# Gate logits carried as eight extra columns of the attention output product, a shorter route lag and a reordered opening, in a gated cross-attention and expert kernel

## Chip, cores and metric

One core of one Trainium2 chip. The metric is the device time of one execution in microseconds.

## What is computed

The inputs are x and a context of the same shape, 128 sequences of 64 tokens with 128 features, in float32. Cut to what matters:

```python
def reference(x, ctx, g_xattn, g_ffn, Wq, bq, Wk, bk, Wv, bv, Wo, bo, w_red, wg, W1, b1, W2, b2):
    # layer norms without scale or shift
    a = attention(layernorm(x) @ Wq + bq, ctx @ Wk + bk, ctx @ Wv + bv, heads=16)   # head size 8, softmax over 64 keys
    x = x + tanh(g_xattn[0]) * (a @ Wo + bo)
    y = layernorm(x)                                                                # 8192 tokens
    logits = (y @ w_red) @ (wg / norm(wg)).T                                        # 8 experts, reduced to 16 features
    gates = softmax(logits); e = argmax(gates); score = max(gates)
    o = gelu(y @ W1[e] + b1[e]) @ W2[e] + b2[e]                                     # hidden size 256
    return x + tanh(g_ffn[0]) * score * o
```

## The kernel before

The 8192 tokens are 64 units of 128 tokens (two sequences each), and four units make a chunk, of which there are 16. Each engine has a program of its own, written out by hand; the order on an engine is the order in the code, and semaphores join the engines.

**Attention part.** A counter k runs over slots, on every engine. In slot k TensorE does, in this order: the score products of unit k - 10 (`scores`, L957 and L962), the products that give the maxima of unit k - 4 (`peaks`, L972), and in one go the products with values and sums of unit k - 11 and the output product of unit k - 12 (`values`, L1036, L1044, L1051). Then comes one quarter of the preparation of chunk s = k // 4: in the first slot of a chunk the transposes of context and normed rows (L1096, L1104) and of the maxima (L1114), then keys (L1120), queries (L1125) and values (L1130). VectorE takes the maximum (L833), the reciprocal of the sums (L839), writes the residual row X (L844) and the normalized head outputs OT (L849). ScalarE does the exponential PT (L485) and the copies out of PSUM. GpSimd norms the next chunk (`norm`, L354), adds the bias row (L359), takes powers (L349, L365) and spreads the maxima (L421). SP issues all row loads, and the spreads of Kd and Qd as DMAs.

**Set-up.** Weights are permuted on VectorE (L586), the bias row tgbo (L616 to L618), the buffers Qd are cleared (L620), masks and the swapped output weights are made in slot 1 (`make_masks`, `make_wo`), gate weights in slots 2 and 5 (`gate_weights`, L652 to L665).

**Routing.** When the four residual units of a chunk are there, VectorE takes their statistics (L678), TensorE transposes them (`turn_gate`, L1069), ScalarE copies them (L516), TensorE multiplies by the combined gate weights wc (`logits`, L1081, in two halves) and ScalarE copies the logits to lg (L536). The units are routed in four groups of 16: `route_peak`, `route_pick`, `count` on TensorE, `route_count`, `route_place`, `route_gate`. Then GpSimd sends each unit's records (the residual row with mean, deviation, gate and token number) by an indirect DMA to the place of its expert in DRAM (`send`, L382); the table `sends` says how many, in which chunk, before and behind the norm.

**Expert part.** 71 tiles of 128 records. The first T1 = 40 are whole tiles that can be formed from groups 0 to 2; the last 31 wait for group 3, which is routed in the first tiles and whose 16 sends stand one after each of the output scatters 5 to 20. For a tile SP loads the records (`record`, L317) into one of NB = 10 buffers, VectorE norms them (L883), TensorE transposes (L1156), makes the hidden product (L1162) with the weights of an expert whose number is read into a register (L1193, four numbers at a time), ScalarE does the gelu (L562), TensorE transposes back (L1173) and makes the output product (L1184), VectorE adds the row (L898), and GpSimd scatters the result to the output (L447). A buffer is loaded again when its scatter has landed.

## Time and profile before

| | us |
|---|---|
| median of 3 runs | 512.17 |
| lowest and highest of them | 509.48, 512.26 |
| profiled execution, whole | 509.22 |
| its span, first to last instruction | 507.5 |
| busy TensorE (matmul), TensorE (weight load) | 400.5, 295.9 |
| busy VectorE, ScalarE, GpSimd | 312.6, 204.2, 272.7 |
| mean granted clock of TensorE | 0.919 of full speed |

Busy times are sums over the span; engines overlap, so they don't add up to it. Times named "at" are counted from the first instruction.

### The profile page before, as it was taken

Reading aid. Unit: us, or ns where it says so; the run is one execution under the profiler, and the core shown is the slowest. Engines: PE = TensorE matmul, PEld = TensorE weight load, DVE = VectorE, ACT = ScalarE, POOL = GpSimd, SP = SyncE. Lnnn points to the kernel's source line nnn. Section 1 sums busy time; section 2 is a strip of 40 time slices with the busy share of each in tenths; the row PEclk is TensorE's granted clock in tenths of the full one; section 3 lists DMA queues with packets and bytes.
Section 4 is the critical chain, followed back from the end, with each engine's and each line's share of the span. In section 5 each row is a group of like instructions: output and inputs, shape, how many; then the busy total and the mean of one; then the engine's idle time right before and its main releaser. Section 6 shows DMA issues by size and latency. Waiting matters only on the chain.

```text
span 507.5 us, 18493 instructions
## 1 busy us (share of the span) xinstructions
PE 400.5 (79%) x7462; PEld 295.9 (58%) x7462; DVE 312.6 (62%) x916; ACT 204.2 (40%) x408; POOL 272.7 (54%) x339
## 2 busy tenths in 40 slices
PE   1478898999999888899887876755876668888783
PEld 1244576667777665667653654444655557767672
DVE  3756787888899755889733665263653336546462
ACT  1134656655665545456532433113222213324230
POOL 5639255655665748645856015351566564654554
PEclk9999999999999989999988889595977779999897
DMA  4114433323331121220111000002132222222220
GB/s 110 52 62 120 116 75 98 100 76 92 93 98 56 51 83 66 69 79 34 47 37 57 25 3 26 30 31 71 56 97 80 73 75 73 83 73 76 74 60 19
DMA packets 45232, 34.21 MB, mean 67 GB/s; under 512 B 7736, under 2 KB 41019, under 8 KB 45147
## 3 DMA queue, kind: packets, MB, share of 16 engines
q1 hardware_dynamic: 39336, 23.69, 16.8%
q0 software_dynamic: 4352, 9.00, 4.8%
q8 instruction: 60, 0.98, 0.8%
q10 hardware_dynamic: 1460, 0.34, 0.3%
q14 instruction: 24, 0.20, 0.1%
HBM read 17.13 MB, written 10.04 MB: 54 GB/s over the span
## 4 chain that ended last, share of the span: by engine, by line
PE 50%; issue 29%; DVE 8%; ACT 4%; another core or an unknown queue 3%; SPq 2%; POOL 1%; DMA 1%; ACTq 0%; POOLq 0%; DVEq 0%
PE m L1184 8%; PE sc L1162 7%; PE pv L1036 5%; PE pv L1051 3%; PE sc L962 3%; PE pv L1044 3%; PE m L1125 3%; ACT PT L485 3%; PE sc L1156 3%; PE pv L1173 2%; PE m L1130 2%; PE sc L957 2%; PE m L1120 2%; PE m L1173 2%
## 5 line engine op out<-in xcount | busy, mean ns | idle before, releaser
L833 DVE TENSOR_REDUCE mx<-sc 128x16 f32<-128x1024 f32 x64 | 78.1, 1221 | 53.4 <-PE sc L972 31.9
L485 ACT ACTIVATE PT<-sc 128x1024 f32<-128x1024 f32 x64 | 65.6, 1025 | 107.9 <-issue 91.6
L447 POOL DMA_INDIRECT out<-fo,rr x71 | 69.4, 977 | 68.0 <-DVE fo L898 47.0
L839 DVE RECIPROCAL rec<-pv 128x128 f32<-128x128 f32 x64 | 61.1, 955 | 36.7 <-remote 22.3
L382 POOL DMA_INDIRECT records<-XR,pos x64 | 63.0, 984 | 18.1 <-issue 18.1
L421 POOL TENSOR_TENSOR MD<-mS,imask 128x512 bf16<-128x512 bf16 x16 | 16.7, 1041 | 83.4 <-ACT mS L532 83.4
L556 ACT ACTIVATE fxT<-sc 128x128 f32<-128x128 f32 x71 | 19.7, 277 | 87.6 <-PE sc L1156 32.4
L1036 PE MATMUL pv<-PT,kz 128*32 128x128 f32 x1024 | 48.7, 289 | 7.5 <-issue 4.7
L1184 PE MATMUL m<-w,fgT 128*128 x284 | 51.9, 309 | 0.0
L1044 PE MATMUL pv<-PT,V 128*32 128x64 f32 x2048 | 47.2, 226 | 5.6 <-issue 5.6
L354 POOL TENSOR_SCALAR xn<-XC,mv,rstd 128x128 f32<-128x128 f32 x64 | 50.4, 796 | 1.7
L1162 PE MATMUL sc<-w,fxT 128*128 x142 | 49.9, 438 | 1.1 <-ACT fxT L556 0.9
L898 DVE SCALAR_TENSOR_TENSOR fo<-m,rr 128x128 f32<-128x128 f32 x71 | 24.7, 348 | 39.8 <-PE m L1184 22.3
L1051 PE MATMUL pv<-wo,OT 128*32 128x128 f32 x1024 | 45.3, 283 | 4.0 <-issue 3.0
L1156 PE MATMUL sc<-ident,fx 128*128 128x128 f32 x71 | 23.1, 325 | 29.3 <-DVE fx L883 23.5
L1036 PEld LDWEIGHTS pv<-PT,kz 128*32 128x32 f32 x1024 | 27.4, 112 | 32.0 <-issue 25.6
L962 PE MATMUL sc<-Qd,kT 32*64 32x256 f32 x1024 | 45.3, 394 | 0.7 <-issue 0.3
L1044 PEld LDWEIGHTS pv<-PT,V 128*32 128x32 f32 x2048 | 40.8, 114 | 8.4 <-issue 8.3
L1184 PEld LDWEIGHTS m<-w,fgT 128*128 128x128 f32 x284 | 41.5, 210 | 1.2
L349 POOL TENSOR_TENSOR rstd<-ve,mhalf 128x4 f32<-128x4 f32 x16 | 16.5, 1034 | 34.9 <-DVE ve L607 34.7
L562 ACT ACTIVATE fg<-sc 128x256 f32<-128x256 f32 x71 | 27.2, 383 | 19.0 <-PE sc L1162 9.8
L1051 PEld LDWEIGHTS pv<-wo,OT 128*32 128x32 f32 x1024 | 28.8, 115 | 6.1 <-issue 4.9
(193 smaller groups left out, 747.6 us busy)
## 6 DMA issues: line engine op xcount, KB each, us to landing
rr<-records SPq DMA_DIRECT2D x71, 72.0 KB
XC<-in_x SPq DMA_DIRECT2D x16, 256.0 KB
C<-in_ctx SPq DMA_DIRECT2D x16, 256.0 KB, 3.6
Qd<-Qf SPq DMA_DIRECT2D x64, 64.0 KB
Kd<-kb SPq DMA_DIRECT2D x64, 32.0 KB
w<-in_L_ffn_W SPq DMA_DIRECT2D x16, 128.0 KB, 3.0
out<-fo,rr POOLq DMA_INDIRECT x71
w1l<-in_L_ffn_W SPq DMA_DIRECT2D x8, 128.0 KB, 3.7
```

The lines of the kernel that those rows point to most:

```text
L354: i = nc.gpsimd.tensor_scalar(xn[:, u, :], XC[c % 2][:, u, :], mv[:, u, 0:1], rstd[:, u:u + 1], ALU.subtract, ALU.mult)
L382: nc.gpsimd.indirect_dma_start(out=records, out_offset=bass.IndirectOffsetOnAxis(ap=pos[:, u:u + 1], axis=0), in_=XR[:, u, :], in_offset=N ...
L447: nc.gpsimd.indirect_dma_start(out=out_rows, out_offset=bass.IndirectOffsetOnAxis(ap=rr[q][:, R_ID:R_ID + 1].bitcast(U32), axis=0), in_=fo ...
L485: nc.scalar.activation(PT[n % 2][:, :, :].rearrange("p (t i) q -> p t (i q)", t=RT), sc[:, :, 256:512], ACT.Exp).then_inc(pt_ok, 1)
L833: nc.vector.tensor_reduce(mx[c % 2][:, :, HI * u:HI * u + HI], sc[:, :, 0:256].rearrange("p t (i k) -> p t i k", i=HI), AX_X, ALU.max).the ...
L839: nc.vector.reciprocal(rec[:, :], pv[:, P:2 * P]).then_inc(rec_ok, 1)
L962: m = nc.tensor.matmul(sc[o, t, 256:512].rearrange("p (i q) -> p i q", i=HI), kT[c % 3][r, tokens(n, b)], Qd[c % 3][r, :, tokens(n, b)], s ...
L1036: nc.tensor.matmul(pv[32 * t:32 * t + 32, P:2 * P], kz[:, 16 - 16 * hh:48 - 16 * hh], PT[n % 2][:, h:h + 2, :].rearrange("p g q -> p (g q) ...
L1044: last = nc.tensor.matmul(pv[32 * t:32 * t + 32, S * g:S * g + S], vf[:, at:at + 32], PT[n % 2][:, h, :], start=False, stop=(hh == 1), ski ...
L1051: last = nc.tensor.matmul(pv[32 * t:32 * t + 32, 2 * P:3 * P], OT[no % 2][:, at:at + 32], wo4[:, t // 2, g, :], start=(g == 0), stop=(g == ...
L1162: nc.tensor.matmul(o, fxT[p][:, :], w1[:, bass.ds(e_of[k], 1), :].rearrange("p o h -> p (o h)"), start=True, stop=True, skip_group_check=T ...
L1184: i = nc.tensor.matmul(o, fgT[p][:, m, :], w2[:, bass.ds(e, 1), m, :].rearrange("p o c -> p (o c)"), start=False, stop=(m == HH - 1), skip ...
```

## The change

The combined gate weights wc are applied to two things instead of the finished residual. The normed rows xT of a chunk are multiplied by wc while they lie in SBUF (`x_logits`, four products with 32 weight columns, one ScalarE copy, one transpose), and VectorE multiplies by the deviation std and writes the result to eight new columns of the record, D to DX. The output weights wo4 get eight columns (Wo times wc, made in set-up), so that the output product is 136 wide and the residual addition finishes row and logits together. The bias row's part is the constant clog. The transposes of the residual, their copy, the old logit products and the copies to lg go. The peak is found without the deviation, and `route_scale` multiplies by it later, for the gate only.

The groups are now 16, 16, 12, 8 and 12 units; T1 becomes 44. `peak_slot`, `pick_slot` and `count_slot` put the routing closer behind the attention, the last group is routed in slots 76 to 78, its 12 sends stand before the first output scatter, and 52 sends lie in the attention part. NB is 16. The expert number is read one at a time, behind the hidden product.

The opening: SP's order of loads, ScalarE permutes the weights, context and keys of chunk 0 before its queries, norms of chunks 0 and 1 on VectorE, three row buffers XC, and the set-up cut over slots 1 to 9. The diff, cut to its core:

```diff
-NB = 10
+NB = 16
-GROUPS = [(0, 16), (16, 32), (32, 48), (48, 64)]
+GROUPS = [(0, 16), (16, 32), (32, 44), (44, 52), (52, 64)]
-SLOTS = NU + LAGO + 2
+SLOTS = NU + LAGO + 3
+def late(g):
+    return GROUPS[g][1] + 17 >= NU
+def peak_slot(g):
+    return GROUPS[g][1] + (12 if late(g) else 14)
+def pick_slot(g):
+    return peak_slot(g) + (0 if late(g) else 1)
 def count_slot(g):
-    r = route_slot(g)
-    return r + 3 if r + 3 < CU * NC else r + 1
+    return GROUPS[g][1] + (13 if late(g) else 17)
...
-        sends = {10: (3, 3), 11: (3, 3), 12: (2, 2), 14: (3, 3), 15: (4, 6), 17: (0, 9), 18: (0, 7)}
+        sends = {9: (0, 4), 10: (3, 3), 11: (3, 3), 13: (0, 4), 14: (3, 3), 15: (2, 4), 16: (6, 6), 17: (4, 4)}
...
 SP:
             load_x(0)
             load_c(0)
             load_x(1)
+            (loads of bvc, bo, wred, wgs; were on ScalarE's queue)
             load_c(1)
+            load_x(2)
+            (load of bw)
...
-            for s in range(NC):
+            def next_loads(s):
                 if s + 2 < NC:
+                    sp.wait_ge(cT_ps, s + 1)
+                    load_c(s + 2)
+                if s + 3 < NC:
                     sp.wait_ge(xn_ok, s + 1)
                     sp.wait_ge(xb_ok, s + 1)
-                    load_x(s + 2)
-                    sp.wait_ge(cT_ps, s + 1)
-                    load_c(s + 2)
+                    load_x(s + 3)
...
 GpSimd:
             nc.gpsimd.memset(V[0][:, :, :, :], 0.0).then_inc(zero_p, 1)
-            norm(0)
+            deviation(0)
+            nc.gpsimd.memset(V[1][:, :, :, :], 0.0).then_inc(zero_p, 1)
+            deviation(1)
...
+            send(*GROUPS[LAST])
             for i in range(NT):
...
-                u = GROUPS[LAST][0] + i - SEND0
-                if GROUPS[LAST][0] <= u < NU:
-                    send(u, u + 1)
...
 VectorE:
+            def x_logits(c):
+                dve.wait_ge(xwt_ps, c + 1)
+                dve.wait_ge(mS_ok, c + 1)
+                dve.wait_ge(std_ok, c + 1)
+                nc.vector.tensor_tensor(XR[:, CU * c:CU * c + CU, D:DX],
+                                        m2[:, 2 * P:3 * P].rearrange("p (u r) -> p u r", u=CU)[:, :, 0:NE],
+                                        std[c % 3][:, :].rearrange("p (u o) -> p u o", o=1).to_broadcast([P, CU, NE]),
+                                        ALU.mult).then_inc(lgx_ok, 1)
...
             stat(0)
             stat_sum(0)
+            nc.vector.memset(Kd[1][:, :, :].bitcast(U32), 0).then_inc(zero_v, 1)
+            norm(0)
+            stat(1)
+            stat_sum(1)
...
+            nc.vector.memset(Qd[1][:, :, :], 0.0).then_inc(zero_v, 1)
+            norm(1)
...
-                    nc.vector.scalar_tensor_tensor(out=X[:, n, :], in0=pv[:, 2 * P:3 * P], scalar=tg[:, 0:1], in1=X[:, n, :],
+                    dve.wait_ge(lgx_ok, n // CU + 1)
+                    nc.vector.scalar_tensor_tensor(out=XR[:, n, 0:DX], in0=pv[:, 2 * P:2 * P + DX], scalar=tg[:, 0:1], in1=XR[:, n, 0:DX],
                                                    op0=ALU.mult, op1=ALU.add).then_inc(x1_ok, 1)
...
                 if k == 1:
                     make_masks()
+                if k == 2:
+                    bias_row()
                     make_wo()
-                if k == 2:
+                if k == 3:
                     gate_weights()
+                if k == 4:
+                    make_wo_end()
                 if k == 5:
+                    reduced_weights()
+                    nc.vector.memset(Qd[2][:, :, :], 0.0).then_inc(zero_v, 1)
+                if k == 6:
+                    turned_weights()
                     gate_weights_end()
...
 TensorE:
-                            last = nc.tensor.matmul(pv[32 * t:32 * t + 32, 2 * P:3 * P], OT[no % 2][:, at:at + 32],
+                            last = nc.tensor.matmul(pv[32 * t:32 * t + 32, 2 * P:2 * P + DX], OT[no % 2][:, at:at + 32],
                                                     wo4[:, t // 2, g, :], start=(g == 0), stop=(g == 1), skip_group_check=True)
...
+            def x_logits(c):
+                pe.wait_ge(xT_sb, c + 1)
+                pe.wait_ge(wc_ok, 1)
                 if c >= 1:
-                    pe.wait_ge(g_xT, c)
+                    pe.wait_ge(lgx_ok, c)
                 for u in range(CU):
+                    i = nc.tensor.matmul(m2[32 * u:32 * u + 32, P:2 * P], wc[:, :], xT[c % 2][:, P * u:P * u + P],
                                          start=True, stop=True, skip_group_check=True)
...
+            def f_expert(k):
+                e_of[k] = nc.values_load(eid[0:1, k:k + 1], (mybir.EngineType.PE,), min_val=0, max_val=NE - 1,
...
                 if 1 <= k <= NT:
                     f_hidden(k - 1)
+                if k < NT:
+                    f_expert(k)
```

## Rows read from the trace of the kernel before

**Rows 1.** The head of the page: the span.

```profile
span 507.5 us, 18493 instructions
```

**Rows 2.** Busy time by stretch; columns: stretch, length, engines, TensorE clock, DMA share, GB/s.

```profile
0.00:51.20 51.20, 28.32 (x145) 15.48 (x145) 29.29 (x90) 13.82 (x26) 31.36 (x65) 1.00 0.31 86
51.20:168.00 116.80, 109.94 (x3209) 81.23 (x3209) 97.35 (x261) 73.85 (x119) 60.59 (x73) 1.00 0.33 89
...
365.00:413.80 48.80, 32.22 (x160) 25.72 (x158) 19.38 (x69) 9.80 (x32) 29.86 (x32) 0.77 0.28 86
413.80:500.60 86.80, 72.92 (x480) 62.27 (x480) 48.61 (x144) 29.41 (x94) 48.68 (x50) 0.95 0.24 70
```

**Rows 3.** Order of time in the opening: start, duration, engine, line, operation.

```profile
9.29 3.14 POOL L354 TENSOR_SCALAR xn<-XC,mv,rstd 128x128 f32<-128x128 f32 x4
...
24.09 1.91 PE L1125 MATMUL m<-xT,wqp 128*128 128x512 f32 x2
...
30.96 1.23 DVE L833 TENSOR_REDUCE mx<-sc 128x16 f32<-128x1024 f32 x1 [2.26 <-PE sc L972]
```

**Rows 4.** Order of time on ScalarE: exponentials of slots 10, 21, 38 and 73.

```profile
51.23 1.02 ACT L485 ACTIVATE PT<-sc 128x1024 f32<-128x1024 f32 x1 [1.52 <-DVE mx L833]
...
91.80 1.02 ACT L485 ACTIVATE PT<-sc 128x1024 f32<-128x1024 f32 x1 [1.84 <-issue]
...
156.52 1.03 ACT L485 ACTIVATE PT<-sc 128x1024 f32<-128x1024 f32 x1 [1.29 <-issue]
...
329.56 1.02 ACT L485 ACTIVATE PT<-sc 128x1024 f32<-128x1024 f32 x1 [3.45 <-PE sc L962]
```

**Rows 5.** The chain that ended last, 112 to 117 us: start, us, what.

```profile
112.16 0.44 PE m L1069 x4
...
113.38 0.57 PE pv L1036 x16
...
114.40 0.44 PE pv L1051 x16
...
115.92 0.35 PE m L1081 x4
```

**Rows 6.** Order of time on VectorE: last residual, first norm, outputs 0, 5, 21, 70.

```profile
337.44 0.34 DVE L844 SCALAR_TENSOR_TENSOR XR<-pv,tg,XR 128x128 f32<-128x128 f32 x1
...
347.90 0.35 DVE L883 TENSOR_SCALAR fx<-rr 128x127 f32<-128x127 f32 x1 [8.53 <-DMA rr<-records]
...
354.76 0.35 DVE L898 SCALAR_TENSOR_TENSOR fo<-m,rr 128x128 f32<-128x128 f32 x1 [0.17 <-PE m L1184]
...
364.98 0.35 DVE L898 SCALAR_TENSOR_TENSOR fo<-m,rr 128x128 f32<-128x128 f32 x1
...
413.76 0.34 DVE L898 SCALAR_TENSOR_TENSOR fo<-m,rr 128x128 f32<-128x128 f32 x1
...
500.20 0.35 DVE L898 SCALAR_TENSOR_TENSOR fo<-m,rr 128x128 f32<-128x128 f32 x1 [0.52 <-PE m L1184]
```

**Rows 7.** The record sends alone (L382), by stretch; busy time and count of GpSimd.

```profile
156.50:329.60 173.10, 40.72 (x41) 0.91 0.15 48
```

**Rows 8.** Groups by line on GpSimd: count, busy, mean ns, idle time before.

```profile
L382 POOL DMA_INDIRECT records<-XR,pos x64 | 63.0, 984 | 18.1 <-issue 18.1
```

**Rows 9.** Order of time on GpSimd: the last send before the expert part.

```profile
342.96 0.96 POOL L382 DMA_INDIRECT records<-XR,pos  x1 [0.30 <-issue]
```

**Rows 10.** VectorE alone, stretches of statistics, peak and pick, place.

```profile
337.80:339.40 1.60, 1.47 (x9) 1.00 0.13 46
348.75:351.10 2.35, 2.18 (x10) 0.50 0.51 132
359.10:360.80 1.70, 1.56 (x8) 1.00 0.19 43
```

**Rows 11.** The loads of expert numbers (L1193): ns min/median/max, first and last start.

```profile
L1193 PEldq TENSOR_LOAD <-eid x18: 328/333/877, 342.1 to 489.5; - x18
```

**Rows 12.** Order of time on TensorE: a tile behind such a load.

```profile
440.96 0.33 PE L1156 MATMUL sc<-ident,fx 128*128 128x128 f32 x1 [0.56 <-issue]
```

More of the change, by code:

```diff
@@ L122, in gated_block @@
         X = XR[:, :, 0:D]
-        XC = [sb(f"XC{i}", [P, CU, D]) for i in range(2)]
+        XC = [sb(f"XC{i}", [P, CU, D]) for i in range(3)]
         C = [sb(f"C{i}", [P, CU, D]) for i in range(2)]
@@ L126, in gated_block @@
         ve, rstd = sb("ve", [P, CU]), sb("rstd", [P, CU])
+        std = [sb(f"std{i}", [P, CU]) for i in range(3)]
         gst, gmv = sb("gst", [P, CU, 6]), sb("gmv", [P, CU, 2])
@@ L129, in gated_block @@
         xn = sb("xn", [P, CU, D])
-        xT, cT, xgT = sb("xT", [P, CT]), sb("cT", [P, CT]), sb("xgT", [P, CT])
+        xT = [sb(f"xT{i}", [P, CT]) for i in range(2)]
+        cT, xwT = sb("cT", [P, CT]), sb("xwT", [P, P])
         Qf = sb("Qf", [P, CT])
@@ L173, in gated_block @@
         m0, m1, m2 = (pb(n, [P, 512]) for n in ("m0", "m1", "m2"))
-        x_in = [sem(f"x_in{i}") for i in range(2)]
+        x_in = [sem(f"x_in{i}") for i in range(3)]
         c_in = [sem(f"c_in{i}") for i in range(2)]
@@ L607, in stat_sum, with norm @@
                 nc.vector.tensor_scalar_add(ve[:, :], mv[:, :, 1], EPS).then_inc(ve_ok, 1)
+            def norm(c):
+                dve.wait_ge(rstd_ok, c + 1)
+                if c >= 1:
+                    dve.wait_ge(xT_ps, c)
+                for u in range(CU):
+                    i = nc.vector.tensor_scalar(xn[:, u, :], XC[c % 3][:, u, :], mv[:, u, 0:1], rstd[:, u:u + 1],
+                                                ALU.subtract, ALU.mult)
+                i.then_inc(xn_ok, 1)
             stat(0)
             stat_sum(0)
+            nc.vector.memset(Kd[1][:, :, :].bitcast(U32), 0).then_inc(zero_v, 1)
+            norm(0)
+            stat(1)
+            stat_sum(1)
             dve.wait_ge(w_in, 16 * NWI)
@@ L827, in _ @@
                     route_count(count_at[k - 1], m0)
+                if j == 1 and 2 <= s < NC + 2:
+                    x_logits(s - 2)
                 if 0 <= n < NU:
@@ L1090, in _ @@
                 values(k)
+                if j == 3 and 1 <= s < NC + 1:
+                    x_logits(s - 1)
+                if k == 0:
+                    setup_attention()
                 if j == 0 and s < NC:
@@ L1132, in _ @@
                     i.then_inc(v_ps, 1)
-                for c in gate_tr.get(k, ()):
-                    turn_gate(c)
-                for c, half in gate_lg.get(k, ()):
-                    logits(c, half)
-                if k == 1:
+                if k == 2:
+                    setup_out()
+                if k == 3:
                     setup_wo()
-                if k == 2:
+                if k == 4:
                     setup_gate()
-                if k == 4:
+                if k == 5:
+                    setup_turn()
                     setup_gate_end()
+                if k == 7:
+                    setup_logits()
+                if k == 8:
+                    setup_logits_end()
                 if k in count_at:
@@ L1156, in f_rows @@
                 nc.tensor.transpose(sc[:, k % 2, 0:P], fx[k % 2][:, :], ident[:, :]).then_inc(f_tr, 1)
+            def f_expert(k):
+                e_of[k] = nc.values_load(eid[0:1, k:k + 1], (mybir.EngineType.PE,), min_val=0, max_val=NE - 1,
+                                         skip_runtime_bounds_check_because="a count of experts, cut at the last one")
             def f_hidden(k):
@@ L1167, in f_turn @@
                 pe.wait_ge(f_g, k + 1)
-                if k == PHASE2 + 2:
-                    pe.wait_ge(cnt_rd, LAST + 1)
-                if k == PHASE2:
-                    count(LAST, f_bank[p][:, 256:512])
                 for m in range(HH):
@@ L1191, in _ @@
                 if k < NT:
-                    if first_of_four(k):
-                        e_of.update(zip(four(k), nc.values_load_multi_w_load_instructions(
-                            eid[0:1, four(k).start:four(k).stop], (mybir.EngineType.PE,), min_val=0, max_val=NE - 1,
-                            skip_runtime_bounds_check_because="a count of experts, cut at the last one")[1]))
                     f_rows(k)
```

335 lines of the change are left out of this document (172 added, 163 removed).

## Prediction, made before the change was run

> **What bounds the kernel now.** I read the page first, then stretches of the span, then the starts of one instruction that comes once per slot, then the chain of waits, and last the order of time at the two seams (opening, handover). The span is 507.5 us [rows 1]; the profiled execution took 509.22, so 1.7 us lie around it. The median of the runs shown is 512.17, 2.95 above the profiled one; I carry the difference in time over to the median unchanged. Runs of this kernel lie 2.8 us apart (509.48 to 512.26), so I take 1%, about 5 us, as what can be told from no change.
>
> The span has four parts [rows 2]. The opening, to 51.2, holds only 28.3 us of matmul. From 51.2 to 168 TensorE is busy 109.9 of 116.8: it is the bound there, with short waits. Expert tiles 5 to 21 (365.0 to 413.8) run at a granted clock of 0.77 and with 32.2 of 48.8 us busy; the 49 tiles after them run at 0.95. So the last third is not one regime but two.
>
> **Opening.** The reader sees a chain [rows 3]: GpSimd's four norms at 9.29 take 3.14 us, the first query product starts only at 24.09, and the first maximum (slot 4) at 30.96; the first exponential (slot 10) is at 51.23 [rows 4]. The query product waits in TensorE's order behind a product that waits for VectorE's masks, and those stand behind VectorE's three clears of Qd. The change loads context into the array first, norms chunks 0 and 1 on VectorE, lets ScalarE permute the weights, and puts each piece of set-up into a slot of its own. I rebuilt the order with the same durations. Norms on VectorE: 4 times about 0.3 us instead of 3.14, so -1.9. Context and keys go first (about 3 us of TensorE and ScalarE work that used to follow the norms). Only one clear of Qd stands before the first norm, and masks and output weights come after the query product is issued; that gives a query product at about 14 and the first maximum at 20: -11. Against it, slots 4 to 10 now hold the rest: the reduced weights, a clear of Qd in slot 5 (together about 4 us of VectorE behind a maximum), two transposes and two small products more; before, these six slots took 20.3 us (51.23 less 30.96). I add 2.5. **Opening: -8.5, bounds -11 and -5.** The upper bound is that slots 4 to 10 swallow half. GpSimd's constants now stand before the norm of chunk 2; my order gives that norm at 31, four us before slot 8 wants it. If that cover goes, the wait falls on TensorE in slot 8.
>
> Context loads move ahead of row loads in SP's order and four small loads move from ScalarE's queue to SP's ahead of context 1; each is about 0.5 us of issue with nothing waiting: zero. The third row buffer starts row loads a chunk earlier: no row load was waited for in the steady slots, so zero too.
>
> **Steady attention, per chunk of four slots.** Removed on TensorE: four transposes of the residual, 0.44 us, and two pairs of logit products, 0.35 each [rows 5]. Of these the 0.44 and one 0.35 lie on the chain; the second pair is in a slot where TensorE waits for ScalarE anyway. Added: four products with 32 weight columns and 128 rows; sixteen such instructions take 0.57 [rows 5], the new ones are eight, so 0.29. One more transpose, a quarter of 0.44 = 0.11. The output product grows from 128 to 136 columns: 0.44 times 8/128 = 0.03 per tile, 0.11 per chunk. On VectorE one more small operation in the slot whose maximum already comes late; the residual addition of 128 columns takes 0.34 at most [rows 6], so 0.2. Sum: -0.44 -0.35 +0.29 +0.11 +0.11 +0.2 = -0.08 per chunk, 16 chunks: -1.5 with rounding towards the two last chunks, whose logits stood exposed. The three ScalarE copies removed per chunk are off this path: nothing. **-1.5, bounds -6 and +4** (all of the removed 0.79 and none of the waits; or every added term and none of the first).
>
> **Record sends in attention.** The costliest thing in the trace has no line of its own. Slot starts [rows 4]: 17 quiet slots from 91.80 to 156.52 take 3.81 us each. The next 35, to 329.56, take 173.0 us where 133.3 would be had: 39.7 us extra, and in that stretch GpSimd issues 41 sends [rows 7]. That is 0.97 us of stall per send; the time is shown as issue on TensorE. A send takes GpSimd 1.27 us with its gap (63.0 + 18.1 over 64) [rows 8], the upper price. The change sends 52 records in attention instead of 41 (and 7 more of before lie between 329.6 and 347.9). 11 more times 0.97: **+10.7, bounds +5 (0.5 each) and +14 (1.27 each)**.
>
> **Handover.** The last residual is written at 337.44, the first tile's norm is at 347.90 [rows 6]: 10.5 us, which end with the record loads behind GpSimd's last send at 342.96 [rows 9]. After the change the eight sends of group 3 are done by about slot 72, so the loads lie ready, and VectorE is late instead: statistics 1.5, peak and pick 2.2, a count on TensorE about 0.8, place 1.6 [rows 10], and joins, 7 us in all. **-3.5, bounds -6 and 0.** Group LAST's routing also leaves the first tiles.
>
> **Expert tiles.** Outputs [rows 6]: tile 5 at 364.98, tile 21 at 413.76, tile 70 at 500.20. The last 49 took 86.4 us, 1.76 each; the sixteen that share GpSimd with the 16 interleaved sends took 3.05 each, 1.29 more: the price of a send, as GpSimd alternates output and record and only 10 buffers let tiles run ahead. After the change 12 sends go first in a row, 15 us, and 16 buffers hold the tiles meanwhile. New: 6.9 us to the first output (347.90 to 354.8), 70 tiles at 1.76 = 123.2, 12 sends at 0.8 = 9.6 (between 0.5 and the 0.97 above; the tiles need fewer instructions per us than a slot): 139.7 against 152.3. **-12.6, bounds -22 (sends free) and -4 (12 at 1.29, and output 16 waiting for its buffer).** SP's blank records follow the sixteenth load instead of the tenth, where outputs are landing either way: zero.
>
> **Expert numbers.** TensorE's queue loads four numbers at once 18 times; after the change one at a time, 71 times. One load takes 0.333 us [rows 11]. It stands behind the hidden product, whose array work covers it; where a load of four stood, most tiles followed at the usual pace, but not that at 440.96. **+1, bounds 0 and 53 times 0.333 = +18.** The Trainium skill, "DMA: Bandwidth & Descriptors", section Latency and other measured facts, gives a register load a floor of about 0.6 us and says the compiler unrolls by four to amortize it, which speaks against this edit. By that figure, as an estimate, fully exposed loads would cost 53 times 0.6 = 32 us.
>
> **Sum:** -8.5 -1.5 +10.7 -3.5 -12.6 +1 = -14.4. The profiled execution would take 494.8, the median 512.17 - 14.4 = about 498.
>
> **Rivals.**
> A, loads exposed. If TensorE's queue holds too little work after the hidden product, each tile waits: 0.33 us for the load, and the array refills. At 440.96, where a load of four falls, the array stood 0.56 idle before the transpose, shown as issue [rows 12]. 53 times 0.56 = 29.7 instead of 1: 512.2 - 15.4 + 29.7 = 526. It decides once the wait passes 0.29 us per tile (15.4 over 53). Against: most tiles behind a load kept pace. Chance 0.1. The skill's floor named above is the same mechanism at a higher price.
> B, the tile loop opens. The last 49 tiles need 0.95 clock and 72.9 of 86.8 us of matmul [rows 2], that is 1.49 per tile. If the waits there come from ten buffers (a record load waits for the output of ten tiles before), sixteen remove them: 70 times 0.27 = -19, so 479. Against: norms follow outputs of VectorE at once, not landings. Chance 0.13.
> C, the gain is eaten early. Opening only -5, steady +4, sends at 1.27 (+14), handover -1, tiles -14 +1: 511, no change. For: the sends are not removed, only moved, and each still costs about 1 us wherever TensorE is busy. Chance 0.2.
> D, the logits do not shorten the route: if the last statistics and GpSimd's power (about 1 us) hold the gate, the handover keeps its 10.5 us: +3.5 on the forecast, 502. It lies in the forecast's range.
>
> **How the numbers follow.** Forecast (with D) 0.57, own range 488 to 506; B 0.13; C 0.2; A 0.1. The range has to leave out A and the low end of B, and reach C: 479 to 512. Faster by over 1% (below 507): nearly all of forecast and B, and a little of C: 0.72. Within 1%: most of C: 0.17. Slower by over 1%: A and a bad C: 0.11.
>
> **What would show it.** First maximum near 20 and first exponential near 43. Slots without sends at 3.8 us. Extra time in sending slots again about 1 us times 52. Between last residual and first tile norm 7 us. Output 0 to 70 in about 133 us, with no stage at 0.77 clock longer than 15 us. Loads of expert numbers 71 times with no idle behind them. It is wrong if the sends of a row of six or twelve cost much more or less than 1 us each, if slots 4 to 10 take over 25 us, or if tiles run at another pace than 1.76.

## The result, and the profile of the changed kernel

The kernel before takes 512.5 us (median of 36 runs, 505.8 to 521.7), the changed one 506.8 (36 runs, 500.7 to 513.2): ratio 0.9893, 95% interval 0.9867 to 0.9918, so 5.5 us or 1.1% faster. Ratios and intervals here and below leave out the runs that lie over 1.5% above the fastest of their kernel; medians are of all runs. I had forecast 498, 14.4 faster: the sign is right, the size is not.

The profiled execution of the changed kernel took 507.16 us with this span, 2.3 shorter than before [rows 1]:

```profile
span 505.2 us, 18460 instructions
```

Busy time by stretch (length, then PE, PEld, VectorE, ScalarE, GpSimd, granted clock, DMA share, GB/s): the opening, the sending slots 38 to 73, the run of twelve sends, and the last 49 tiles. They answer to [rows 2].

```profile
0.00:43.84 43.84, 27.11 (x162) 15.76 (x162) 36.15 (x103) 15.35 (x32) 24.55 (x60) 0.77 0.44 107
...
152.18:342.19 190.01, 151.91 (x3503) 99.13 (x3497) 110.56 (x325) 70.67 (x107) 103.62 (x127) 0.87 0.15 47
...
363.81:379.50 15.69, 5.93 (x28) 3.91 (x26) 2.97 (x16) 1.08 (x4) 10.20 (x11) 0.64 0.18 57
...
412.70:496.96 84.26, 69.31 (x480) 58.49 (x478) 47.17 (x143) 28.75 (x93) 48.50 (x50) 1.00 0.24 68
```

ScalarE in order of time, the exponentials of slots 10, 38 and 73, against 51.23, 156.52 and 329.56 of before [rows 4]:

```profile
43.84 1.02 ACT L522 ACTIVATE PT<-sc 128x1024 f32<-128x1024 f32 x1 [1.53 <-DVE mx L907]
...
152.18 1.02 ACT L522 ACTIVATE PT<-sc 128x1024 f32<-128x1024 f32 x1 [1.42 <-issue]
...
342.19 1.02 ACT L522 ACTIVATE PT<-sc 128x1024 f32<-128x1024 f32 x1 [2.41 <-PE sc L1059]
```

VectorE in order of time: last residual, first tile norm, outputs 0, 1, 2, 21 and 70, against [rows 6]:

```profile
351.14 0.36 DVE L919 SCALAR_TENSOR_TENSOR XR<-pv,tg,XR 128x136 f32<-128x136 f32 x1 [1.34 <-PE pv L1148]
...
357.35 0.34 DVE L970 TENSOR_SCALAR fx<-rr 128x127 f32<-128x127 f32 x1
...
363.81 0.35 DVE L985 SCALAR_TENSOR_TENSOR fo<-m,rr 128x128 f32<-128x128 f32 x1
...
368.12 0.35 DVE L985 SCALAR_TENSOR_TENSOR fo<-m,rr 128x128 f32<-128x128 f32 x1 [2.54 <-remote]
...
379.50 0.35 DVE L985 SCALAR_TENSOR_TENSOR fo<-m,rr 128x128 f32<-128x128 f32 x1 [5.72 <-remote]
...
412.70 0.34 DVE L985 SCALAR_TENSOR_TENSOR fo<-m,rr 128x128 f32<-128x128 f32 x1
...
496.96 0.35 DVE L985 SCALAR_TENSOR_TENSOR fo<-m,rr 128x128 f32<-128x128 f32 x1 [1.10 <-PE m L1269]
```

Stage by stage, change against before: opening -7.4; slots 10 to 38 +3.05 (108.34 against 105.29); slots 38 to 73 +17.0 (190.01 against 173.04); slot 73 to the last residual +1.1; last residual to first norm -4.25 (6.21 against 10.46); first norm to last output -12.7 (139.61 against 152.30); the tail +0.9. The sum is -2.3. The profiled execution of before lies 3.3 us under its median and that of the change 0.4 over its own, so the medians lie 5.7 apart.

A reader should stop at slots 38 to 73. Both ends of the kernel together gave 24.4 us (23.6 forecast), and the middle took 20 back. This is how it looks inside, from 158 us on, slot 40, GpSimd and TensorE in order of time:

```profile
157.86 1.13 POOL L402 DMA_INDIRECT records<-XR,pos  x1 [0.52 <-issue]
158.12 0.40 PE L1141 MATMUL pv<-PT,V 128*32 128x64 f32 x15
...
158.72 0.30 PE L1141 MATMUL pv<-PT,V 128*32 128x64 f32 x4 [0.20 <-issue]
159.29 0.98 POOL L402 DMA_INDIRECT records<-XR,pos  x1 [0.30 <-issue]
159.45 0.30 PE L1141 MATMUL pv<-PT,V 128*32 128x64 f32 x4 [0.42 <-issue]
160.19 0.31 PE L1141 MATMUL pv<-PT,V 128*32 128x64 f32 x4 [0.43 <-issue]
160.58 0.96 POOL L402 DMA_INDIRECT records<-XR,pos  x1 [0.30 <-issue]
160.95 0.33 PE L1141 MATMUL pv<-PT,V 128*32 128x64 f32 x5 [0.45 <-issue]
161.84 0.96 POOL L402 DMA_INDIRECT records<-XR,pos  x1 [0.30 <-issue]
162.39 0.44 PE L1148 MATMUL pv<-wo,OT 128*32 128x136 f32 x4 [1.11 <-issue]
```

While GpSimd works on a row of sends, TensorE gets only four or five of its small products about every 0.75 us and stands between them on nothing that the profile shows. In a quiet slot all 32 of that line take 0.63.

### The profile page after: what moved, and what is told of

The parts are those of the page before. It is cut to its first block, busy times and chain, and to the rows that moved or that the text cites. A ratio compares the mean times of both kernels' runs of the same rounds, so it can differ in the third digit from the quotient of the medians.

```text
span 505.2 us, 18460 instructions
## 1 busy us (share of the span) xinstructions
PE 391.5 (77%) x7423; PEld 278.2 (55%) x7423; DVE 324.2 (64%) x965; ACT 197.3 (39%) x381; POOL 269.3 (53%) x347
## 4 chain that ended last, share of the span: by engine, by line
PE 31%; issue 8%; another core or an unknown queue 7%; DVE 6%; ACT 1%; POOL 1%; POOLq 0%; DVEq 0%; ACTq 0%
PE m L1269 6%; PE sc L1251 6%; PE sc L1241 3%; PE pv L1148 3%; PE pv L1141 2%; PE pv L1133 2%; PE pv L1258 2%; PE m L1258 2%; PE sc L1059 1%; DVE fx L970 1%; PE sc L1054 1%; ACT PT L522 1%; PE m L1266 1%; DVE mx L907 1%
## 5 line engine op out<-in xcount | busy, mean ns | idle before, releaser
L402 POOL DMA_INDIRECT records<-XR,pos x64 | 63.0, 985 | 22.8 <-issue 17.8
L1141 PE MATMUL pv<-PT,V 128*32 128x64 f32 x2048 | 52.7, 231 | 13.1 <-issue 13.0
L1148 PE MATMUL pv<-wo,OT 128*32 128x136 f32 x1024 | 54.8, 305 | 10.0 <-issue 8.3
L1133 PE MATMUL pv<-PT,kz 128*32 128x128 f32 x1024 | 45.9, 290 | 10.5 <-DVE XR L919 6.9
L1141 PEld LDWEIGHTS pv<-PT,V 128*32 128x32 f32 x2048 | 43.8, 117 | 18.3 <-issue 17.9
L1269 PE MATMUL m<-w,fgT 128*128 x284 | 48.8, 296 | 0.1
L1251 PE MATMUL sc<-w,fxT 128*128 x142 | 45.9, 406 | 0.6 <-ACT fxT L580 0.2
L1133 PEld LDWEIGHTS pv<-PT,kz 128*32 128x32 f32 x1024 | 26.6, 113 | 34.7 <-issue 22.8
L378 POOL TENSOR_SCALAR xn<-XC,mv,rstd 128x128 f32<-128x128 f32 x56 | 44.1, 797 | 0.0
L1148 PEld LDWEIGHTS pv<-wo,OT 128*32 128x32 f32 x1024 | 32.4, 120 | 16.6 <-issue 14.6
L1269 PEld LDWEIGHTS m<-w,fgT 128*128 128x128 f32 x284 | 38.6, 197 | 1.0 <-issue 0.2
L1054 PE MATMUL sc<-MD,usel 32*64 32x256 bf16 x512 | 23.7, 305 | 15.2 <-ACT PT L522 12.2
```

The costliest lines, as they stand in the source:

```text
L378: i = nc.gpsimd.tensor_scalar(xn[:, u, :], XC[c % 3][:, u, :], mv[:, u, 0:1], rstd[:, u:u + 1], ALU.subtract, ALU.mult)
L402: nc.gpsimd.indirect_dma_start(out=records, out_offset=bass.IndirectOffsetOnAxis(ap=pos[:, u:u + 1], axis=0), in_=XR[:, u, :], in_offset=N ...
L1133: nc.tensor.matmul(pv[32 * t:32 * t + 32, P:2 * P], kz[:, 16 - 16 * hh:48 - 16 * hh], PT[n % 2][:, h:h + 2, :].rearrange("p g q -> p (g q) ...
L1141: last = nc.tensor.matmul(pv[32 * t:32 * t + 32, S * g:S * g + S], vf[:, at:at + 32], PT[n % 2][:, h, :], start=False, stop=(hh == 1), ski ...
L1148: last = nc.tensor.matmul(pv[32 * t:32 * t + 32, 2 * P:2 * P + DX], OT[no % 2][:, at:at + 32], wo4[:, t // 2, g, :], start=(g == 0), stop= ...
L1251: nc.tensor.matmul(o, fxT[p][:, :], w1[:, bass.ds(e_of[k], 1), :].rearrange("p o h -> p (o h)"), start=True, stop=True, skip_group_check=T ...
```

## Experiments

Starts below are those of the slots' exponentials in each kernel's trace. The "stall" of the sends is the length of slots 38 to 73 over 126.6 us, which is what they take in the changed kernel without sends. Each length is read from one trace.

| kernel | median us | ratio to before | slot 10 | slot 38 | slot 73 | slots 38 to 73 | first norm to last output |
|---|---|---|---|---|---|---|---|
| before | 512.5 | 1 | 51.23 | 156.52 | 329.56 | 173.0 | 152.3 |
| change | 506.8 | 0.989 | 43.84 | 152.18 | 342.19 | 190.0 | 139.6 |
| b_sends_last | 524.1 | 1.026 (1.019 to 1.033) | 49.87 | 155.50 | 285.31 | 129.8 | 151.7 |
| a_sends_last | 515.5 | 1.011 (1.004 to 1.017) | 44.67 | 151.59 | 278.20 | 126.6 | 142.3 |
| a_setup_apart | 506.0 | 0.987 (0.982 to 0.992) | 44.23 | 152.50 | 338.01 | 185.5 | 141.6 |
| a_ten_buffers | 505.1 | 0.986 (0.976 to 0.996) | 43.82 | 150.71 | 338.83 | 188.1 | 138.7 |
| a_sends_as_before | 499.0 | 0.976 (0.970 to 0.983) | 44.68 | 151.59 | 330.96 | 179.4 | 141.5 |
| a_small_extras | 582.4 | 1.138 (1.129 to 1.147) | 44.56 | 150.68 | 416.34 | 265.7 | 142.2 |
| a_four_loads | 505.5 | 0.988 (0.981 to 0.995) | 44.66 | 151.76 | 341.35 | 189.6 | 137.9 |
| a_opening | 501.5 | 0.978 | 41.01 | 147.38 | 329.64 | 182.3 | 143.0 |
| a_short_runs | 495.2 | 0.966 (0.961 to 0.972) | 44.15 | 151.80 | 326.30 | 174.5 | 142.1 |
| a_opening_short_runs | 491.3 | 0.957 (0.951 to 0.963) | 39.28 | 147.94 | 324.39 | 176.5 | 141.1 |
| a_interleaved | 510.6 | 0.994 (0.991 to 0.997) | 45.23 | 152.18 | 338.40 | 186.2 | 149.1 |
| a_plain_extras | 478.5 | 0.933 (0.926 to 0.939) | 45.08 | 151.91 | 310.75 | 158.8 | 142.7 |
| a_pauses | 490.4 | 0.968 (0.960 to 0.976) | 43.81 | 150.31 | 325.74 | 175.4 | 137.7 |
| a_paced | 469.0 | 0.926 (0.919 to 0.933) | 43.83 | 150.14 | 303.24 | 153.1 | 139.3 |
| a_opening_paced | 463.1 | 0.912 (0.904 to 0.919) | 39.38 | 147.26 | 299.90 | 152.6 | 140.3 |

The ratios are to the kernel before as it was timed beside each: its median was 510.1 to 512.8, but 505.3 beside the last three, a_pauses, a_paced and a_opening_paced. Across that seam ratios compare better than microseconds. The ratio of a_opening is of plain medians and has no interval: its four runs are 495.4, 498.3 (the traced one), 504.7 and 506.7.

How far traces of the same code lie apart: slots 10 to 38 of the changed order take 106.1 to 108.7 us in fifteen traces. Slots 38 to 73 with the sends where the change has them take 190.0, 189.6, 188.1, 186.2 and 185.5 (change, a_four_loads, a_ten_buffers, a_interleaved, a_setup_apart), and 182.3 in a_opening; the change is the highest of them. First norm to last output, with the row of twelve and sixteen buffers, takes 137.7 to 143.0 in twelve traces.

### Both kernels without sends in attention

```diff
-        sends = {9: (0, 4), 10: (3, 3), 11: (3, 3), ...
+        sends = {}
...
-            send(*GROUPS[LAST])
+            send(0, NU)
```

In the kernel before the 48 sends of groups 0 to 2 move in the same way (`send(0, GROUPS[LAST][0])`); its last 16 stay between the outputs.

> The changed kernel with all 52 records of groups 0 to 3 sent after the attention loop instead of inside it; nothing else differs. Theory 1 (each send stalls TensorE about 1.1 us wherever it falls in attention, 52 x 1.09 = 56.7 us): the 35 slots 38 to 73 take 133 us instead of 190, the first exponential of slot 73 comes near 285.5 instead of 342.2, and slots 10 to 38 stay at 108 us. Then 52 sends of 1.27 us stand bare ahead of the first tile norm (66 us), so the total comes out near 510 to 518, against 507. Theory 2 (the new output product and logit columns make the late slots long, the sends only partly): the 35 slots keep 145 us or more.

> The kernel before with its 48 records of groups 0 to 2 sent after the attention loop; nothing else differs. By theory 1 the 35 slots 38 to 73 take 133 us instead of 173.0, slots 10 to 38 stay at 105.3, and the total is 520 to 530, since 48 x 1.27 = 61 us stand bare. Side by side with the changed kernel treated alike this prices the new gate path without any send: if the two sets of 63 slots differ by less than 2 us the gate path costs nothing (forecast -1.5), if by 5 us or more it costs what the slots 10 to 38 hinted at (+0.44 a chunk).

Measured: the exponentials of slots 38 and 73 on ScalarE in a_sends_last, and then in b_sends_last:

```profile
151.59 1.02 ACT L522 ACTIVATE PT<-sc 128x1024 f32<-128x1024 f32 x1 [1.37 <-issue]
...
278.20 1.02 ACT L522 ACTIVATE PT<-sc 128x1024 f32<-128x1024 f32 x1 [2.09 <-PE sc L1059]
```

```profile
155.50 1.02 ACT L486 ACTIVATE PT<-sc 128x1024 f32<-128x1024 f32 x1 [1.29 <-issue]
...
285.31 1.02 ACT L486 ACTIVATE PT<-sc 128x1024 f32<-128x1024 f32 x1 [1.51 <-PE sc L963]
```

Theory 1 holds. The sends cost 173.0 - 129.8 = 43.2 us for 41 before (1.05 each) and 190.0 - 126.6 = 63.4 for 52 after the change (1.22 each; 1.13 to 1.22 over the five traces with these places, 1.07 in a_opening). Without any send, slots 10 to 73 take 235.4 in the old order and 233.5 in the new one: the gate path gains 1.9 us, near the forecast of 1.5 but less than traces of one order differ. Of the +3 of slots 10 to 38, 1.3 stays without sends (106.9 against 105.6), and slots 38 to 73 give 3.2 back. The same 35 slots of a_sends_last, by stretch:

```profile
151.59:278.20 126.61, 111.56 (x3503) 78.96 (x3497) 110.83 (x325) 70.60 (x106) 52.04 (x75) 1.00 0.13 40
```

The same 3503 products take 111.6 us at a clock of 1.00 here, and 151.9 at 0.87 in the change. So of the 63.4 us some 40 are products that take longer, and 23 are gaps. Part of the 40 is the clock: in slot 40 TensorE was busy 0.64 of the 2 us from 160 and 0.87 of the next 2, and from 164 to 166 the granted clock is 0.50, the level of 1.2 GHz. If the products went with the mean clock, 111.6 / 0.87 = 128 us, so 17 of the 40, as an estimate. The rest goes with the gaps: four products issued alone count 0.30 us, and all 32 in one go 0.63, because they overlap. In total both kernels are slower, as the sends then stand alone in front of the tiles: 52 of them fill 65.7 us on GpSimd (290.27 to 355.94).

### GpSimd beside VectorE in the opening

```diff
             nc.gpsimd.memset(V[0][:, :, :, :], 0.0)...
             deviation(0)
-            nc.gpsimd.memset(V[1][:, :, :, :], 0.0)...
             deviation(1)
...
+            pool.wait_ge(wo4_ok, 1)
             with_bias(0)
+            nc.gpsimd.memset(V[1][:, :, :, :], 0.0)...
             with_bias(1)
```

> The changed kernel with GpSimd's clears of V1 and V2 and its two bias additions held back until VectorE has its output weights (slot 4), so that GpSimd stands still beside VectorE's norms and set-up. Theory 1 (VectorE is held up by GpSimd's work beside it: norms of chunk 0 2.64 us against 0.92, wo4 5.71 us): those groups fall to about 1 us each, the first query product comes 1.5 us earlier, the first maximum 4 to 7 us earlier (16 to 19 instead of 22.85), the first exponential 2 to 6 earlier, total -2 to -6. Theory 2 (they are long for their own sake, or wait for the memory loads): first maximum within 1 us of 22.85, total unchanged.

VectorE in the opening of the change, then GpSimd's work that lies beside it:

```profile
7.42 2.64 DVE L633 TENSOR_SCALAR xn<-XC,mv,rstd 128x128 f32<-128x128 f32 x4
...
16.66 5.71 DVE L678 TENSOR_SCALAR wo<-wo,bmask 128x128 f32<-128x128 f32 x2
18.75 3.62 DVE L688 TENSOR_SCALAR nrm<-nrm 8x1 f32<-8x1 f32 x1
...
22.85 1.21 DVE L907 TENSOR_REDUCE mx<-sc 128x16 f32<-128x1024 f32 x1
```

```profile
7.60 1.81 POOL L407 MEMSET V<- 128x2048 f32 x1
...
16.25 2.50 POOL L370 TENSOR_TENSOR XR<-XC,tgbo 128x512 f32<-128x512 f32 x2 [2.92 <-DVE tgbo L654]
18.68 1.82 POOL L414 MEMSET V<- 128x2048 f32 x1
...
22.35 0.19 POOL L427 IOTA pos<- 128x64 int32 x1
```

And VectorE in a_setup_apart:

```profile
7.42 1.12 DVE L634 TENSOR_SCALAR xn<-XC,mv,rstd 128x128 f32<-128x128 f32 x4
...
18.14 0.48 DVE L679 TENSOR_SCALAR wo<-wo,bmask 128x128 f32<-128x128 f32 x2
18.54 0.13 DVE L689 TENSOR_SCALAR nrm<-nrm 8x1 f32<-8x1 f32 x1
...
19.44 1.23 DVE L908 TENSOR_REDUCE mx<-sc 128x16 f32<-128x1024 f32 x1 [0.33 <-PE sc L1070]
...
25.69 4.27 DVE L698 TENSOR_SCALAR wredT<-wredT,wmean 16x128 f32<-16x128 f32 x1
26.36 3.60 DVE L700 COPY wgT<-m 16x8 f32<-16x8 f32 x1
```

An operation on 8 x 1 numbers took 3.62 us (to 22.37) beside GpSimd's clear and the row of small instructions that follows it without a gap up to 22.5, and 0.13 without them. The first maximum comes 3.4 us earlier, and then the stall returns in slot 5 (4.27 and 3.60 us), where the clears now stand; slot 10 and the total gain nothing. The mechanism of theory 1 is shown, its sum failed. The Trainium skill, "GPSIMD Engine Reference", section Key points, says that GpSimd shares its SBUF interfaces with VectorE and contends with those instructions of VectorE that run in a two-port mode or have two SBUF inputs. These rows agree that VectorE is held up beside GpSimd; in which mode its instructions ran, they don't show.

So a_opening takes the work away instead of moving it:

```diff
-            nc.gpsimd.memset(V[1]...) / memset(V[2]...)
+            pool.wait_ge(wo4_ok, 1)     # ahead of with_bias(0), (1)
+   ScalarE, k == 4: activation(V[i], kz[:, 40:41] broadcast, Copy) for i in (1, 2)
-                if s == 1: constants()
+                if s == 3: constants()  # behind the norm
```

> The changed kernel with GpSimd kept off while VectorE does its set-up: V1 and V2 are cleared by ScalarE in slot 4, the two bias additions wait for the output weights of slot 4, and the constants stand behind the norm of chunk 4. Holding GpSimd back alone brought the first maximum from 22.85 to 19.44 us, and the stalls came back in slot 5, beside the clears (VectorE 4.27 and 3.60 us for small operations there). Theory 1 (GpSimd's work beside VectorE's is the whole loss): first maximum 19.4, first exponential 37 to 40 instead of 43.8, total -3 to -6. Theory 2 (slots 4 to 10 are bound by something else, TensorE's and ScalarE's chain): first maximum 19.4 but first exponential still 42 or later, total within 2 us.

First maximum 18.94, first exponential 41.01: 2.8 us ahead of the change, whose opening gave 43.8 to 45.2 in the other traces. That lies between the two theories; slots 4 to 10 still take 22 us. What holds them is in TensorE's order of time, two key products of the same form:

```profile
21.69 1.13 PE L1172 MATMUL m<-cT,wkp 128*128 128x512 f32 x2 [0.72 <-ACT cT L502]
...
36.10 2.07 PE L1172 MATMUL m<-cT,wkp 128*128 128x512 f32 x2 [0.15 <-ACT cT L502]
```

Between them TensorE waits 2.2 us for VectorE, up to 25.25. From 28 to 36 the granted clock is 0.50 (1.2 GHz) and TensorE busy 7.1 of 8, with products that take nearly twice as long. In the change it is the same from 24 to 40 us, busy 14.0 of 16 at 0.50. In the kernel before the record has 1.00 there, but the same product takes 2.08 (at 35.01), so its slots 4 to 10 went at the lower pace as well.

The total's drop of 5 is more than the opening's 3. The runs of this kernel lie 11 us apart, so the rest can't be placed.

### Ten buffers, four loads, interleaved sends

```diff
-NB = 16
+NB = 10
```

> The changed kernel with 10 record and output buffers instead of 16. My forecast had sixteen buffers hold the tiles while 12 sends go first: with ten, output 10 would wait for a scatter that stands behind the sends, so up to 6 tiles x 1.76 = 10 us are lost at the front; theory 1 +2 to +6, since the tiles stall beside the sends anyway. Rival (the buffers open the whole tile loop): every tile slower, 70 x 0.1 to 0.27, +7 to +19. Third: nothing changes, within 1 us, since the sends stall TensorE and not the buffers.

First norm to last output 138.7 against 139.6: the third case. The sixteen buffers do nothing that these traces show, and rival B is ruled out.

```diff
-                if k < NT: f_expert(k)      # one load, behind the hidden product
+                if k < NT: f_expert(k)      # four on every fourth tile, ahead of f_rows
```

> The changed kernel with the expert numbers loaded four at a time ahead of every fourth tile's transpose, as before the change. Forecast of that term was +1 us for the single loads (bounds 0 and +18). Theory 1 (single loads are hidden behind the hidden product): tiles 21 to 70 stay at 84.3 us within 1.5, total within 2 us of the change. Rival (they cost what one load takes, 0.33 us a tile): this kernel is 10 us or more faster in its 71 tiles. Third (four in a row were the dearer form): tiles 21 to 70 take 86 us or more, total +2 to +5.

Tiles 21 to 70 took 82.8 against 84.3, the whole part 137.9 against 139.6, the total 1.3 us less: the single loads are hidden or cost at most 1 to 2 us in all. Rival A is ruled out as well: a single load takes 0.300 us (median of 71 in the change), not the 0.6 of the estimate in the prediction, and it is covered.

```diff
-            send(*GROUPS[LAST])
             for i in range(NT):
                 ...
+                if GROUPS[LAST][0] + i < NU: send(...one...)
```

> The changed kernel with the twelve sends of the last group issued one behind each of the first twelve outputs, as the kernel before did with its sixteen, instead of all twelve ahead of the first output. My forecast put the gain of the expert part in this: 1.29 us for an interleaved send, 0.8 for one in the run. Theory 1: first tile norm to last output grows from 139.6 by 12 x 0.5 = 6 us, total +4 to +7. Rival (the gain came from the smaller group and from routing that left the first tiles, not from the row): within 2 us.

The part grew by 9.5 us (149.1), more than the 6 expected, though the total grew by only 3.8. Against the 137.7 to 143.0 of the row of twelve, an interleaved send costs 0.5 to 1.0 us more. In the change the row takes output 1 to 2 from 1.7 to 11.4 us, which is 9.7, or 0.8 a send as forecast; but output 0 to 1 takes 4.3 too, and with that it is 1.0. The waits of VectorE ahead of these two outputs (2.54 and 5.72 us) have no releaser in the profile ("remote"), so what holds the tiles beside the row is open.

### The place of the sends

```diff
-        sends = {9: (0, 4), 10: (3, 3), 11: (3, 3), 13: (0, 4), 14: (3, 3), 15: (2, 4), 16: (6, 6), ...
+        sends = {10: (3, 3), 11: (3, 3), 12: (2, 2), 14: (3, 3), 15: (4, 6), 16: (6, 6), 17: (4, 4)}
```

> The changed kernel with the first 32 sends placed as in the kernel before (runs of 3, 3, 3, 3, 2, 2 from chunk 10 on, then 3, 3, 4, 6) and the other 20 as in the change. The first 16 sends cost the kernel before 12.7 us over their three chunks of slots, and the changed kernel 21.0. Theory 1 (the place decides: the change's run of four stands in the slot's densest part, while two of the old ones stand where TensorE waits): the first 16 fall to 13 to 16 us, slots 38 to 73 take 182 to 186 instead of 190.0, total -4 to -8 against the change. Theory 2 (the changed order of TensorE's work in a slot makes any send dearer, 1.22 against 1.05): the first 16 stay at 20 or more and the total is unchanged. Range of the total 498 to 508.

Slots 38 to 73 fall to 179.4, the stall to 52.8 us or 1.01 a send, the price of before; 7.8 us go from the total (6.5 against a_four_loads, timed beside it). The number of sends is that of the change, so it is their place that made them dearer. Against a_sends_last, three sends ahead of the norm made their slot 1.85 us longer, three behind it 3.7.

```diff
+        sends = {9: (0, 2), 10: (3, 2), 11: (3, 2), 12: (2, 2), 13: (2, 2), 14: (3, 2), 15: (3, 4), 16: (4, 4), 17: (4, 4), 18: (4, 0)}
```

> The changed kernel with its 52 sends in shorter runs: 2 or 3 ahead of the norm of a chunk and 2 behind it, from chunk 9 to 15, then fours, the last four a chunk later. In the run with the old places, three sends ahead of the norm (slots 41, 45, 57) made their slot 1.85 us longer, three behind it (slots 43, 47, 59) 3.7, four ahead 3.7, and pairs 0.5 to 0.9. Theory 1 (a slot swallows the first send or two of a run in its own waits, and each one more costs a full 1.27): slots 38 to 73 take 168 to 175 us against 190.0 and 179.4, total 489 to 496. Theory 2 (every send costs the same, only the places ahead of the norm are cheap): 176 to 182, total 497 to 501.

> The changed kernel with both repairs: GpSimd kept off VectorE's set-up (first exponential at 41.0 instead of 43.8 to 44.7) and the short runs of sends. If the two are independent the savings add: -3 and whatever the short runs give. Theory 1: 486 to 493. Theory 2 of the short runs: 494 to 498.

174.5 us and a total of 495.2, at the upper edge of theory 1: shorter rows of sends are cheaper (0.92 a send). With the repaired opening it is 491.3, another 3.9 off: the two add.

### What a send costs, and what a pause does

```diff
+                    if u < GROUPS[LAST][0]:
+                        nc.gpsimd.indirect_dma_start(out=records, ...ap=spare[0:8, u:u + 1]..., in_=blank[0:8, :]...)
```

> The changed kernel with one more indirect write behind each of the 52 sends of attention: 8 rows of a blank tile to spare rows, so one sixteenth of a record's bytes and rows; the output is the same. It prices what of a send stalls TensorE. Theory 1 (GpSimd's work on a send as such, whatever its size, starves TensorE of instructions): the 35 slots 38 to 73 grow by another 40 to 60 us, total +40 to +60. Theory 2 (the rows or bytes are what costs): an extra costs at most 1/16 of 1.22 plus some hundred ns of GpSimd, slots 38 to 73 grow by 4 to 15 us, total about +5 to +15.

GpSimd's groups by line (count, busy us, mean ns, idle before):

```profile
L405 POOL DMA_INDIRECT records<-XR,pos x64 | 64.7, 1010 | 22.8 <-issue 17.9 <-DVE XR L823 4.9
...
L408 POOL DMA_INDIRECT records<-blank,spare x52 | 45.8, 881 | 15.8 <-issue 15.8
```

An indirect write of 8 rows takes GpSimd nearly as long as one of 128 (881 ns and 1010), and costs TensorE more than a send on average: 75.7 us for 52, 1.45 each, above theory 1's 40 to 60. The extras also make every run of index-list writes twice as long. The number of rows and bytes is not the price; the instruction is.

```diff
-                        nc.gpsimd.indirect_dma_start(...)
+                        pool.dma_start(records[at:at + 8, :], blank[0:8, :])
```

> The changed kernel with one more plain write (8 rows, fixed address, no index list) issued by GpSimd behind each of the 52 sends of attention. The same number of indirect writes of 8 rows cost 75.7 us over slots 38 to 73, 1.45 each, though they carried a sixteenth of a record. Theory 1 (any write that GpSimd issues starves TensorE while GpSimd prepares it): 0.8 to 1.2 us each, +40 to +60. Theory 2 (only the form with an index list does): under 0.3 each, less than +15, though GpSimd is busy 0.8 us with each (the plain write of the blank block took it 0.78).

Theory 2 has the sign, and it goes further than that: the kernel with 52 more writes is 28 us faster than the one without. GpSimd is busy 0.56 us with each (29.1 us in all), and the stall, with sends and plain writes together, is 32.2 us, half of that of the 52 sends alone. A plain write costs TensorE less than it gives back: in the time that it takes, TensorE catches up. Was it the write or the pause?

```diff
+                    if u < GROUPS[LAST][0]:
+                        nc.gpsimd.tensor_tensor(idle[:, u, :], one4[:, :], mhalf[:, :], ALU.pow)
```

> The changed kernel with one small GpSimd operation (128x4, about 1.04 us) behind each of the 52 sends of attention; places and numbers as in the change. Theory 1 (a pause of any kind between two sends lets TensorE catch up): the stall over slots 38 to 73 falls from 63.4 to 25 to 38 us, as with the plain writes (32.2), total 475 to 488. Theory 2 (the plain write itself did it): the stall stays at 60 or more and GpSimd is 54 us busier, total 507 to 530.

The stall was 48.8 us, between the two theories, and the total 490.4. The waits of TensorE over slots 38 to 73 (waited for, us in total, times, longest) tell why; first the change, then a_pauses:

```profile
PE pv L1141 <- issue: 11.8, 25, 1.1
PE pv L1148 <- issue: 7.2, 19, 1.1
...
PE pv L1133 <- issue: 3.5, 7, 1.4
```

```profile
PE sc L1059 <- POOL MD L450: 26.1, 6, 6.4
PE sc L1059 <- ACT PT L527: 11.1, 6, 5.7
...
PE pv L1146 <- issue: 2.4, 6, 0.5
```

The issue waits are nearly gone (29.6 us in the change with all its lines, 2.7 here): a pause that is no write does it too. What is left is another wait. GpSimd is busy 153.5 of 175.4 us, and its spread of the maxima (MD) comes late, 26.1 us in six waits. So of the pause alone the price of a send would be lower than these 48.8 us say.

### Sends dealt out one by one

```diff
                 for u in range(CU):
                     i = nc.gpsimd.tensor_scalar(xn[:, u, :], ...)
+                    one_send()
                 with_bias(c)
+                one_send()
...
+        # chunks from 15 on: send i waits for a slot's exponential or residual
+                    pool.wait_ge(pt_ok, min(k - LAG2, NU))  /  pool.wait_ge(x1_ok, min(k - LAGO + 1, NU))
```

> The changed kernel with its 52 sends dealt out one by one between GpSimd's ordinary instructions: one behind each of the four normalizations of a chunk and one behind the bias addition (up to six a chunk, chunks 10 to 14), and from chunk 15 on one or two a slot, released by that slot's exponential or residual, the last four in chunk 18. No instruction is added. Theory 1 (the run, not the number, is the price): stall over slots 38 to 73 of 10 to 35 us instead of 63.4, total 455 to 480. Theory 2 (each send costs about 1 us wherever it stands): 50 us or more, total 493 to 505.

> As the kernel with the sends dealt out one by one, and GpSimd kept off VectorE's set-up in the opening (which took 5 us off the change, 3 of them at the first exponential). The two should add: 3 to 5 us faster than with the dealt-out sends alone.

a_paced, the waits of TensorE over the same slots, and their stretch:

```profile
PE sc L1083 <- ACT PT L551: 6.3, 8, 0.9
PE pv L1177 <- issue: 5.6, 17, 0.4
PE pv L1170 <- issue: 5.0, 13, 0.4
```

```profile
150.14:303.24 153.10, 130.35 (x3503) 86.64 (x3497) 110.52 (x325) 70.90 (x107) 103.19 (x124) 0.97 0.18 57
```

The stall falls from 63.4 to 26.5 us for the 49 sends that now lie in the stretch, 0.54 each, the clock is back at 0.97, and no issue gap is longer than 0.5 us. The three others stand behind slot 73, which takes 8.6 us to the last residual against 8.2 without sends. The kernel takes 469.0 us, 7.4% less than before, with no write and no arithmetic added, only waits of GpSimd. With the opening repaired it takes 463.1, 8.8% less than before; the repair gives 5.9, a little over the 3 to 5 expected. That is the version that beats both.

## Why the prediction was wrong

- **Sends in attention: this step failed.** The forecast was +10.7 (bounds +5 and +14), from "11 more times 0.97"; the kernels without sends show 63.4 - 43.2 = +20.2, and +15.7 with the lowest of the five traces that have these places. The mechanism, a stall of TensorE under GpSimd's sends, was right; the price was taken as a constant. 11 more sends at the 1.05 of before are 11.6, and all 52 at 0.165 more are 8.6. The second term is the place: with the old places it is gone (1.01). The 0.97 itself was a little low, as the quiet slots that it was measured against took 3.81 us, and the sending slots without their sends 3.71. The stall is also not all "shown as issue": in the kernel before, gaps are 18.3 of the 43.2, and the rest is longer busy time. My upper bound took the time that GpSimd needs for one send for the most it can cost, and priced only the added sends, not the 41 that moved too.
- **Steady attention** (forecast -1.5, bounds -6 and +4): -1.9 where no send disturbs it. In the trace of the change, slots 10 to 38 show +3.05, most of it three single slots of 4.8 to 5.3 us. Slot 31 is there in every trace of the new order (5.3 to 5.4 us against 3.7), and the rows ahead of its exponential show the fault of the opening again. VectorE's comparison takes 2.02 beside GpSimd's subtraction on the weights (0.29 each time in the kernel before), and the maximum stands behind it, at 128.01:

```profile
126.06 2.02 DVE L782 TENSOR_TENSOR oh<-ky,col 128x128 bf16<-128x128 f32 x1
```

```profile
125.51 2.43 POOL L394 TENSOR_TENSOR w<-w,w1l 128x1024 f32<-128x1024 f32 x1
```

  The other two, slots 18 and 22, hold a wait of TensorE on issue of 1.1 and 1.2 us with no send near. They are not in every trace, and what makes them is open.
- **Opening** (-8.5, bounds -11 and -5): -7.4, and the first maximum at 22.85 instead of 20. I added durations as rows had them and left out that GpSimd's clears and additions now stand beside VectorE's set-up: the 3.4 us of a_setup_apart. Slots 4 to 10 took 21.0, less than the 22.8 of the forecast, which hides part of it.
- **Handover** (-3.5): -4.25. The path now ends on VectorE, 6.2 us in every trace of the change that has its sends in attention; rival D (logits don't shorten it) did not come.
- **Expert tiles** (-12.6) and **expert numbers** (+1): together -12.7, against -11.6. The row of twelve cost 0.8 to 1.0 each (0.8 forecast), and the last 49 tiles took 1.72 each (1.76 forecast); the two cancel, which is luck. My cover for the row, sixteen buffers, had no part in it.
- Slot 73 to the last residual and the tail were left at zero and cost 2.0 together.
- Rival C (511, no change, sends at 1.27) lies nearer to the result than its 0.2 said, and for the reason it gave: "the sends are not removed, only moved". Its other terms did not come: the opening gave 7.4 and not 5, the handover 4.25 and not 1.

## What to carry to other kernels

A background task is priced by where and how densely it is issued, not by its number: when a change moves such tasks, price all that move, from the rows at the new place, and not only the added ones. Here index-list writes of GpSimd in a row starved a TensorE that works through many small products; put other GpSimd work between them, but keep GpSimd's own deadline (here the spread) clear. When two engines' set-up is overlapped, look whether VectorE's small operations lie beside GpSimd's clears and additions.

## What the runs showed of the hardware that was not expected

- An indirect write of 8 rows takes GpSimd 881 ns and one of 128 rows 1010; under rows of them TensorE issues four or five small products per 0.75 us, and stands on issue. With plain writes of GpSimd (559 ns) between them the stall is halved. The trace shows that TensorE waits for nothing recorded, not which resource it lacks. The Trainium skill, "Runtime: NRT & Kernel Launch", section Instruction fetch mechanics, says that instructions come in blocks through a queue of the engine's own and that this is mostly hidden. In slots 38 to 73 without sends, TensorE's waits show no issue in the new order and one of 0.2 us in the old one, which agrees; whether this is the queue that fails under the sends, no run here shows.
- 3503 products took 111.6 us at a granted clock of 1.00 without sends and 151.9 at 0.87 with them: the stall shows as gaps and as longer products.
- VectorE's operation on 8 x 1 numbers took 3.62 us beside a clear of GpSimd and the small instructions behind it, and 0.13 alone; a comparison of 128 x 128 took 2.02 beside a subtraction of GpSimd, and 0.29 in the kernel before.
- After a short stand of TensorE in the opening the granted clock was 0.50 for 16 us of nearly full work (24 to 40 us in the change).
